# Graph attention and routed feed-forward on one core: the value products one step later, three turned buffers, a ring of 39 rows

## The chip, the cores and the metric

The kernel runs on one core of one Trainium2 chip. A core has a matrix engine (TensorE, PE in the profile; its weight loads are listed as PEld), three engines for elementwise work (VectorE or DVE, ScalarE or ACT, GpSimd or POOL), a sequencer that issues plain transfers (SyncE or SP), and 16 DMA engines that serve all queues. Each engine works through its own list of instructions in order; the lists meet only at semaphores. PSUM is where the matmuls write, SBUF is the working memory. The metric is the device time of one execution in microseconds (us); lower is better.

## The reference, cut to what matters

```
h = layernorm(x)                                   # x: 4096 x 512, adj: 4096 x 4096, about 4 ones in a row
q, k, v = h @ Wq.T + bq, h @ Wk.T + bk, h @ Wv.T + bv
z = (q @ k.T) / sqrt(512) * adj;  z[z == 0] = -10000
x = x + relu(softmax(z, axis=1) @ v)
h = layernorm(x)
light = gelu(rms(h) * gl @ w1l + b1l) @ w2l + b2l                       # all 4096 tokens
pick 512 tokens by 50 steps of coordinate descent on h @ routing_token
heavy = gelu(rms(h[picked]) * gh @ w1h + b1h) @ w2h + b2h               # the picked tokens
out = x + light, plus heavy * score at the picked tokens
```

## The kernel before, in words

The program has three stages with barriers between them. `scan_and_project` reads the adjacency matrix, lists the few ones of each row and writes two tables to HBM: the normalised rows (y) and the queries with the key matrix already folded in (q). `attend_listed` does the attention on the listed neighbours alone, and `feed_forward` does the rest.

In `attend_listed` the 4096 tokens are sorted by their number of neighbours into 32 tiles of 128. A tile has 2 to 16 neighbour slots (`K_OF`): in groups of four tiles 4 4 3 3, 7 6 5 4, 8 6 5 3, 16 2 2 2, 16 2 2 2, 8 6 5 3, 7 6 5 4, 4 4 3 3, in all 160 slots. Tile u and its group g = u // 4 go through these operations:

- POOL gathers the tile's own q and y rows (`own_src`) and, for each slot, 128 neighbour rows of 512 floats (`y_src`, a ring of `RING` rows; the slots are numbered c = 0 to 159, slot c lies in place c % RING). The gathers are issued in 32 pieces, a quarter of a group's slots each. A gather into a used place waits until the mix of the tile that held it is done (`mix_done`).
- DVE takes the dot product of own query and neighbour row, slot by slot (`dots`, piece p in step p), and once for each group the softmax: `maxima` and `weights`.
- ACT makes a diagonal matrix of the weights of each slot (`diagonals`), and PE adds up the neighbours' rows with them (`mix_rows`, `u_bank`, two passes of 512 columns for a slot, both float32).
- ACT copies the mix out (`leave_mix`), PE turns it in four blocks (`turn_mix`, into the single bank `t_bank`), ACT copies the upper half of its digits (`high_mix`) and DVE the lower (`low_mix`) into `mix_t`, and PE multiplies with the value matrix in 12 products and one for the bias (`values`, `o_bank`). `turn_mix` of the next tile may not write into `t_bank` before `low_mix` has read it.
- ACT takes the relu (`leave_values`), DVE adds the residual row (`residual`, x1) and the routing dot product (`routes`), ACT the sum of squares; for each group DVE works out the norms in a chain of 17 small operations (`gains`), and then ACT normalises (`norms`), PE turns (`turn_y2`), ACT and DVE copy out, and SP stores (`x1tab`, `y2ttab`).

The order of all this is written out by hand. Every engine runs the same loop over steps; in step s it handles tile s - lag of each operation, with the lags `OWN, MIX, TURN_MIX, VALUES, NORM, TURN_Y2, LEAVE_Y2`. Within a step PE does `values`, `turn_mix`, `turn_y2`, `mix_rows`; DVE does, where a group begins, `maxima` and `weights`, then `dots`, `gains` (for a group, in the step in which its first tile has the lag `NORM`), `residual`, `low_mix`, `low_y2`, `routes`; ACT does `leave_mix`, `exps`, `diagonals`, `leave_values`, `high_mix`, `rest_rows`, `high_y2`, `squares`, `norms`, `own_rows`. A group begins in the steps 4, 8, ... 32 (lag `MIX` = 4).

Of the kernel before, what the change touches and what calls it, by code (L numbers as in the profile page):

```python
# [7 lines left out]
ALU = mybir.AluOpType  # L8
ACT = mybir.ActivationFunctionType
AX_X = mybir.AxisListType.X  # L10
F32 = mybir.dt.float32
F16 = mybir.dt.float16
# [3 lines left out]
P = 128  # L16
# [5 lines left out]
NT = N // P  # L22
KC = D // P
# [64 lines left out]
def wait(eng, sem, value):  # L88

    if value > 0:  # L90
        eng.wait_ge(sem, value)
# [23 lines left out]
def prefix_classes(pe, keep, ps, h):  # L115
    flat = keep["ranking"]["hot"][:, :, :].rearrange("p c i -> p (c i)")
    pe.matmul(ps[:, 0, :], keep["before"][:, :], flat, start=True, stop=True)
    return pe.matmul(ps[:, 1, :], keep["ones16"][:, :], flat, start=True, stop=True)
# [593 lines left out]
                    queries(t)  # L712


RING = 41
QR, XR, X1R, QP = 5, 5, 5, 8
DIAGS = 19
JUNK = 2
LEAD = 4
OWN, MIX, TURN_MIX, VALUES, NORM, TURN_Y2, LEAVE_Y2 = 2, 4, 5, 6, 10, 11, 11  # L720
OVER_STEP = 3
FIRST_SCATTER, SCATTERED = GROUP, 2
RSQRT_GUESS = 0x5F3759DF
NEWTON = 3
LAST_STEP = NT + 12


def at(step, lag):

    return step - lag if 0 <= step - lag < NT else None  # L730
# [27 lines left out]
def attend_listed(nc, keep, rtok, qytab, ranktab, nattab, x1tab, y2ttab, sem):  # L758
# [5 lines left out]
    with ExitStack() as ctx:  # L764
        def sb(name, shape, dt):
            return ctx.enter_context(nc.sbuf_tensor(name, shape, dt))

        def pb(name, shape, dt):
            return ctx.enter_context(nc.psum_tensor(name, shape, dt))

        def sems(*names):
            return [sem(n) for n in names]

        w = keep["ranking"]
        rk, idx, valid = keep["rk"], keep["idx"], keep["valid"]
        y_src = sb("y_src", [P, RING, D], F32)
        own_src, x_tok = sb("own_src", [P, QR, 2, D], F32), sb("x_tok", [P, XR, D], F32)
# [4 lines left out]
        rr, rr_t = sb("rr", [P, GROUP, 32], F16), sb("rr_t", [32, 2, GROUP, P], F16)  # L782
        diag = sb("diag", [P, DIAGS, P], F32)
        mix = sb("mix", [P, 2, D], F32)
        mix_t = sb("mix_t", [P, 2, KC, 2, P], F16)
        val = sb("val", [P, 2, D], F32)
        x1 = sb("x1", [P, X1R, D], F32)
        square_junk = sb("square_junk", [P, D], F32)
# [9 lines left out]
        t_bank = pb("t_bank", [P, KC, P], F32)  # L798
        o_bank = [pb(f"o_bank{b}", [P, D], F32) for b in range(2)]
# [14 lines left out]
        diag_ready, mix_done, mix_left, mt_full, mt_high, mt_low = sems(  # L814
            "diag_ready", "mix_done", "mix_left", "mt_full", "mt_high", "mt_low")
        o_full, o_left, x1_ready, mean_ready, squared = sems("o_full", "o_left", "x1_ready", "mean_ready", "squared")
# [3 lines left out]
        with nc.Block() as block:  # L820
            @block.sync
            def _(sp):
# [10 lines left out]
                sp.dma_start(rk[:, HALF:NT, :].rearrange("p b n -> p (b n)"), rank_halves[1]).then_inc(rk_in, 16)  # L833
                for step in range(LAST_STEP):
                    if at(step, VALUES) is not None:
# [9 lines left out]
            def _(pool):  # L845
# [9 lines left out]
                def gather(p):  # L855
                    wait(pool, dots_done, PIECE0[max(0, p - QP + 1)])
                    for c in piece(p):
                        u = TILE_OF[c]
                        n = c - CHUNK0[u]
                        if opens(c):  # L860
                            gather_own(u, p)
                        if c >= RING and (c == PIECE0[p] or TILE_OF[c - RING] != TILE_OF[c - RING - 1]):
                            pool.wait_ge(mix_done, TILE_OF[c - RING] + 1)
                        pool.indirect_dma_start(out=y_src[:, c % RING, :], out_offset=None, in_=qy_rows,  # L864
                                                in_offset=bass.IndirectOffsetOnAxis(ap=idx[:, u, n:n + 1], axis=0)
# [16 lines left out]
            @block.tensor  # L882
            def _(pe):
                ident, ident16 = keep["ident"], keep["ident16"]
                pe.wait_ge(class_ready, 1)
                prefix_classes(pe, keep, rank_bank, 1).then_inc(prefixed, 1)

                def turn_rest(g):
                    pe.wait_ge(rr_ready, g + 1)
                    wait(pe, rr_left, g)  # L890
                    for r in range(GROUP):
                        last = pe.transpose(rr_bank[:, r, :], rr[:, r, :], ident16[:, :])
                    last.then_inc(rr_full, 1)

                def mix_rows(u):
                    b = u % 2
                    if u % GROUP == 0:
                        turn_rest(u // GROUP)
                    wait(pe, mix_left, u - 1)
                    for n in range(K_OF[u]):  # L900
                        if n == 0 or n == K_OF[u] // 2:
                            pe.wait_ge(diag_ready, 2 * u + 1 + (n > 0))
                        pe.matmul(u_bank[b][:, :], diag[:, (CHUNK0[u] + n) % DIAGS, :], y_src[:, (CHUNK0[u] + n) % RING, :],  # L903
                                  start=(n == 0), stop=False, skip_group_check=True)
                    pe.wait_ge(rr_left, u // GROUP + 1)
                    pe.matmul(u_bank[b][:, :], rr_t[:, u // GROUP % 2, u % GROUP, :], keep["ym"][:, :], start=False, stop=True,
                              skip_group_check=True).then_inc(mix_done, 1)

                def turn_mix(u):
                    pe.wait_ge(mix_left, u + 1)  # L910
                    wait(pe, mt_low, u)
                    for k in range(KC):
                        last = pe.transpose(t_bank[:, k, :], mix[:, u % 2, k * P:(k + 1) * P], ident[:, :])
                    last.then_inc(mt_full, 1)

                def values(u):
                    pe.wait_ge(mt_low, u + 1)
                    wait(pe, o_left, u - 1)
                    for k in range(KC):
                        for e, f in PASSES:  # L920
                            pe.matmul(o_bank[u % 2][:, :], mix_t[:, u % 2, k, e, :], keep["wv"][:, k, f, :],  # L921
                                      start=(k == 0 and e + f == 0), stop=False)
                    pe.matmul(o_bank[u % 2][:, :], keep["c64"][:, :], keep["bvw"][:, :], start=False, stop=True).then_inc(o_full, 1)

                def turn_y2(u):
                    pe.wait_ge(y2_ready, u + 1)
                    wait(pe, y2_low, u - 1)
                    if u == 0:
                        pe.wait_ge(filed, 1)
                    for k in range(KC):  # L930
                        last = pe.transpose(y2_bank[u % 2][:, k, :], y2[:, u % 2, k * P:(k + 1) * P], ident[:, :])
                    last.then_inc(y2_full, 1)

                for step in range(LAST_STEP):
                    if at(step, VALUES) is not None:
                        values(step - VALUES)
                    if at(step, TURN_MIX) is not None:
                        turn_mix(step - TURN_MIX)
                    if at(step, TURN_Y2) is not None:
                        turn_y2(step - TURN_Y2)  # L940
                    if at(step, MIX) is not None:
                        mix_rows(step - MIX)
                    if step == OVER_STEP + 1:
                        pe.wait_ge(over_ready, 1)
                        pe.matmul(over_bank, keep["ones"][:, :], w["over"][:, 0:1], start=True, stop=True).then_inc(over_sum, 1)

            @block.scalar
            def _(act):
# [31 lines left out]

                def high_mix(u):
                    act.wait_ge(mt_full, u + 1)
                    wait(act, o_full, u - 1)
                    act.activation(mix_t[:, u % 2, :, 0, :], t_bank[:, :, :], ACT.Copy).then_inc(mt_high, 1)

                def leave_values(u):
                    act.wait_ge(o_full, u + 1)
# [19 lines left out]

                for step in range(LAST_STEP):
                    if at(step, TURN_MIX) is not None:
# [21 lines left out]
            def _(dve):  # L1031
# [19 lines left out]
                def dots(p):  # L1051
                    dve.wait_ge(y_in[p % QP], gathered(p))
                    wait(dve, routed, p - VALUES)
                    for c in piece(p):
                        u = TILE_OF[c]
                        n = c - CHUNK0[u]
                        wait(dve, dots_done, c - JUNK + 1)
                        dve.tensor_tensor_reduce(out=dot_junk[:, c % JUNK], in0=own_src[:, u % QR, 0], in1=y_src[:, c % RING],  # L1058
                                                 scale=1.0, scalar=rk[:, TILES[u], SHIFT:SHIFT + 1], op0=ALU.mult, op1=ALU.add,
# [27 lines left out]

                def low_mix(u):
                    dve.wait_ge(mt_high, u + 1)
                    dve.tensor_tensor(mix_t[:, u % 2, :, 1, :], t_bank[:, :, :], mix_t[:, u % 2, :, 0, :], ALU.subtract).then_inc(mt_low, 1)  # L1090

                def residual(u):
                    dve.wait_ge(o_left, u + 1)
# [46 lines left out]
                dve.wait_ge(ranked, 1)  # L1140
                for step in range(LAST_STEP):
                    if at(step, MIX) is not None and (step - MIX) % GROUP == 0:
# [931 lines left out]
```

## Time and profile before

| | us |
|---|---|
| median of 3 runs (875.55, 880.21, 880.56) | 880.21 |
| the profiled execution's own time | 879.01 |
| its span from the first to the last instruction | 877.3 |
| attention: first gather issued to last turn of the normalised rows | 268.48 to 640.27 |
| mean granted TensorE clock, as a share of full speed | 0.887 |

The profile shows one execution. A timeline row has the start in us from the span's beginning, the length, the engine, the line, what is written and read, and in brackets how long the engine stood idle before it and whose end let it go on; a row without brackets followed the one before it at once. Neighbouring instructions of a kind are merged (x12 is twelve of them). A window row has the busy time of each engine in a stretch. The sum of a prediction for this kernel stands against the profiled execution's 879.01 us, 1.2 us under the median.

### The profile page before, as it was taken

The numbers are of one execution on the slowest core, as the hardware profiler recorded it, in microseconds if no ns is written. First come the engines' busy times: TensorE is split into PE (matmuls) and PEld (weight loads), VectorE is DVE, ScalarE is ACT, GpSimd is POOL, SyncE is SP. The second block draws the span as 40 slices with busy tenths as digits, with TensorE's granted clock in tenths as the row PEclk, the third lists the DMA queues.
The fourth block names the chain that finished last, engine by engine and source line by source line (L and its number), as shares of the span: only waits on it lengthen the run. The fifth ranks groups of instructions, "written<-read, shape, count | busy, mean of one in ns | idle before, by whom it ended". The sixth has DMA issues, their size and how long they took to land. (4 is left out here: it accounts for less than half of the span.)

```text
span 877.3 us, 10487 instructions
## 1 busy us (share of the span) xinstructions
PE 672.3 (77%) x3209; PEld 324.2 (37%) x3209; DVE 575.4 (66%) x1686; ACT 467.0 (53%) x719; POOL 432.8 (49%) x422
## 2 busy tenths in 40 slices
PE   5667566756870267869997989999549989699896
PEld 2323233333330123324443434444225545244342
DVE  4897785778975545468858598764525489657500
ACT  3778697966890134436747366767527570027300
POOL 2245467578625777777767477573100034441000
PEclk9867888979795587989998999999859998899999
DMA  9999999999965655589988588711258757762000
GB/s 339 398 410 400 343 353 392 413 365 411 374 239 179 212 182 176 175 269 274 272 260 267 185 278 270 242 51 73 96 193 289 247 170 247 237 212 91 1 24 25
DMA packets 82822, 211.22 MB, mean 241 GB/s; under 512 B 13125, under 2 KB 14149, under 8 KB 82761
## 3 DMA queue, kind: packets, MB, share of 16 engines
q1 hardware_dynamic: 59784, 139.60, 43.2%
q0 software_dynamic: 22976, 70.90, 26.3%
q8 instruction: 28, 0.46, 0.2%
q14 instruction: 34, 0.27, 0.1%
HBM read 166.85 MB, written 43.61 MB: 240 GB/s over the span
## 5 line engine op out<-in xcount | busy, mean ns | idle before, releaser
L864 POOL DMA_INDIRECT y_src<-qytab,idx x160 | 164.8, 1030 | 56.7 <-issue 47.2
L452 DVE FIND_INDEX8 raw<-ones,adj_sb 128x8 uint32<-128x1032 f32 x128 | 154.5, 1225 | 0.0
L903 PE MATMUL u_bank<-y_src,diag 128*128 128x512 f32 x320 | 147.7, 610 | 3.4 <-ACT diag L965 3.4
L1058 DVE CUSTOM_DVE_ANT_0 dot_junk<-own_src,y_src,rk 128x512 f32<-128x512 f32 x160 | 110.5, 750 | 53.4 <-DMA y_src<-qytab,idx 51.6
L564 ACT ACTIVATE counted_junk<-adj_sb 128x4096 f16<-128x4096 uint32 x32 | 115.9, 3621 | 14.6 <-DMA adj_sb<-in_adj 14.6
L921 PE MATMUL o_bank<-wv,mix_t 128*128 128x512 f16 x384 | 100.4, 418 | 29.6 <-DVE mix_t L1090 29.6
L687 PE MATMUL ps_q<-m_hl,y_t 128*128 128x512 f16 x384 | 103.8, 410 | 12.6 <-ACT q L581 6.6
L903 PEld LDWEIGHTS u_bank<-y_src,diag 128*128 128x128 f32 x320 | 59.9, 195 | 68.4 <-issue 67.8
L386 POOL TENSOR_SCALAR y<-xg,mv,rstd 128x512 f32<-128x512 f32 x32 | 66.5, 2078 | 31.8 <-DMA qytab<-y 27.7
L1615 POOL DMA_INDIRECT out<-res,tok x32 | 31.9, 995 | 97.1 <-DVE res L1678 95.0
L667 PE MATMUL ps_t<-ident,y_rows 128*128 128x128 f16 x256 | 23.9, 249 | 62.8 <-POOL y_rows L391 62.7
L921 PEld LDWEIGHTS o_bank<-wv,mix_t 128*128 128x128 f16 x384 | 37.5, 105 | 82.8 <-DVE mix_t L1090 32.1
L391 POOL TENSOR_TENSOR y_rows<-y,y_rows 128x512 f16<-128x512 f32 x32 | 37.1, 1159 | 46.6 <-ACT y_rows L570 46.6
L1097 DVE CUSTOM_DVE_ANT_0 x<-val,x_tok 128x512 f32<-128x512 f32 x32 | 22.2, 694 | 55.7 <-ACT val L989 51.6
L965 ACT ACTIVATE diag<-ident,z 128x128 f32<-128x128 f32 x160 | 49.9, 389 | 12.0 <-DVE z L1082 12.0
L575 ACT ACTIVATE y_t<-ps_t 128x1024 f16<-128x1024 f16 x32 | 32.8, 1026 | 39.5 <-PE ps_t L667 39.4
L2005 PE MATMUL ps_h<-res,w1l_hl 128*128 128x512 f16 x192 | 50.3, 387 | 2.4 <-DMA res<-y2ttab 2.4
L2022 PE MATMUL ps_o<-w2l_hl,g_hl 128*128 128x512 f16 x192 | 51.9, 394 | 0.0
L851 POOL DMA_INDIRECT own_src<-qytab,tok x32 | 33.3, 1040 | 37.2 <-POOLq L84 15.4
L878 POOL DMA_INDIRECT nattab<-shares,tok x32 | 32.4, 1011 | 37.7 <-DVE shares L1126 28.6
L687 PEld LDWEIGHTS ps_q<-m_hl,y_t 128*128 128x128 f16 x384 | 31.5, 101 | 41.1 <-issue 17.2
L994 ACT ACTIVATE square_junk<-x,mean_neg 128x512 f32<-128x512 f32 x32 | 23.0, 720 | 43.6 <-DVE mean_neg L1100 43.4
(339 smaller groups left out, 1222.8 us busy)
## 6 DMA issues: line engine op xcount, KB each, us to landing
adj_sb<-in_adj SPq DMA_DIRECT2D x32, 2048.0 KB, 11.7
xg<-in_x SPq DMA_DIRECT2D x8, 1024.0 KB, 13.4
qytab<-y SPq DMA_DIRECT2D x32, 256.0 KB, 11.2
qytab<-q SPq DMA_DIRECT2D x32, 256.0 KB, 11.1
x1tab<-x SPq DMA_DIRECT2D x32, 256.0 KB, 4.5
y2ttab<-y_t SPq DMA_DIRECT2D x32, 256.0 KB, 3.9
res<-y2ttab SPq DMA_DIRECT2D x8, 1024.0 KB, 5.6
res<-x1tab SPq DMA_DIRECT2D x8, 1024.0 KB, 6.1
```

The source lines that it names most:

```text
L386: pool.tensor_scalar(y32[:, t % 4], xg[:, g % 2, s], mv[:, g % 2, s, 0:1], rstd[:, g % 2, s:s + 1], ALU.subtract, ALU.mult).then_inc(y_rea ...
L391: pool.tensor_tensor(y_rows[:, t % 3, 1, :], y32[:, t % 4], y_rows[:, t % 3, 0, :], ALU.subtract).then_inc(rows_low, 1)
L452: last = dve.max_index(raw[:, t // GROUP % 2, t % GROUP, r * FIRST:(r + 1) * FIRST], ones8[:, :], adj_sb[:, t % ADJ, r, :])
L564: act.activation(counted_junk[:, :].rearrange("p (r j) -> p r j", r=SEGS), adj_sb[:, t % ADJ, :, 0:SEG].bitcast(U32), ACT.Sign, accum_out= ...
L687: pe.matmul(ps_q[t % 2][:, :], y_t[:, t % 3, e, c, :], m_hl[:, c, f, :], start=(c == 0 and e + f == 0), stop=False, skip_group_check=True)
L864: pool.indirect_dma_start(out=y_src[:, c % RING, :], out_offset=None, in_=qy_rows, in_offset=bass.IndirectOffsetOnAxis(ap=idx[:, u, n:n + ...
L903: pe.matmul(u_bank[b][:, :], diag[:, (CHUNK0[u] + n) % DIAGS, :], y_src[:, (CHUNK0[u] + n) % RING, :], start=(n == 0), stop=False, skip_gr ...
L921: pe.matmul(o_bank[u % 2][:, :], mix_t[:, u % 2, k, e, :], keep["wv"][:, k, f, :], start=(k == 0 and e + f == 0), stop=False)
L965: ins = act.activation(diag[:, (CHUNK0[u] + n) % DIAGS, :], keep["ident"][:, :], ACT.Copy, scale=z[:, u, n:n + 1])
L1058: dve.tensor_tensor_reduce(out=dot_junk[:, c % JUNK], in0=own_src[:, u % QR, 0], in1=y_src[:, c % RING], scale=1.0, scalar=rk[:, TILES[u], ...
L2005: last = pe.matmul(ps_h[2 * (g % 2) + c][:, :], w1l_sb[:, e, k, c * P:(c + 1) * P], y_in_t[g % 2][:, :, k, f, :], start=(k == 0 and e + f ...
L2022: last = pe.matmul(ps_o[t % 2][:, :], g_hl[:, g, e, c, s * P:(s + 1) * P], w2l_sb[:, f, c, :], start=False, stop=(c == HIDDEN - 1 and e == 1))
```

## The change

`VALUES` grows from 6 to 7, so `values`, `leave_values`, `residual`, `squares`, `routes` and the store of x1 of a tile come one step later, two steps after its `turn_mix` in place of one. `NORM`, `TURN_Y2` and `LEAVE_Y2` grow by one with it, and the loop has one more step (45 for 44). The turned mix gets three buffers in place of two, since it lies a step longer, the own x rows six in place of five, and the ring of gathered rows shrinks from 41 places to 39 to make room. No instruction is added or taken away.

```diff
-RING = 41
-QR, XR, X1R, QP = 5, 5, 5, 8
+RING = 39
+QR, XR, X1R, QP = 5, 6, 5, 8
+MT = 3
 DIAGS = 19
-OWN, MIX, TURN_MIX, VALUES, NORM, TURN_Y2, LEAVE_Y2 = 2, 4, 5, 6, 10, 11, 11
+OWN, MIX, TURN_MIX, VALUES, NORM, TURN_Y2, LEAVE_Y2 = 2, 4, 5, 7, 11, 12, 12
-LAST_STEP = NT + 12
+LAST_STEP = NT + LEAVE_Y2 + 1
-        mix_t = sb("mix_t", [P, 2, KC, 2, P], F16)
+        mix_t = sb("mix_t", [P, MT, KC, 2, P], F16)
                 def high_mix(u):
                     act.wait_ge(mt_full, u + 1)
-                    wait(act, o_full, u - 1)
-                    act.activation(mix_t[:, u % 2, :, 0, :], t_bank[:, :, :], ACT.Copy).then_inc(mt_high, 1)
+                    wait(act, o_full, u - MT + 1)
+                    act.activation(mix_t[:, u % MT, :, 0, :], t_bank[:, :, :], ACT.Copy).then_inc(mt_high, 1)
```

`values` and `low_mix` take `u % MT` for `u % 2` in the same way. The lines after the new line 718 are numbered one higher than before.

The first place is DVE between the dot products of step 15 and the maxima of step 16, where the group of the first 16-slot tile begins. Before it reads (L1058 dots, L1097 and L1100 residual, L1090 low_mix, L1131 low_y2, L1106 routes, L1067 and L1068 maxima):

```order
L1058 ISA dot_junk,z<-own_src,y_src,rk 128x512
L1058 ISA z 128x1
L1097 ISA x,sum_x<-val,x_tok 128x512
L1097 ISA sum_x 128x1
L1100 TENSOR_SCALAR mean_neg<-sum_x 128x1
L1090 TENSOR_TENSOR mix_t<-t_bank,mix_t 128x4x128
L1131 TENSOR_TENSOR y_t<-y_bank,y_t 128x4x128
L1106 ISA dot_junk,dot<-x,rt_row 128x512
L1106 ISA dot 128x1
L1067 TENSOR_TENSOR z<-z,valid 128x4x16
L1068 TENSOR_SCALAR fill<-z 128x64
```

The dot products run straight into the residual; the chain of `gains` of this group (L1115 to L1126) stands a step earlier, before the residual of step 14.

On DVE in the same place, the change has (every line one higher; L1125 to L1127 are the end of the chain of `gains`, whose 17 operations follow the last dot product of step 15):

```order
L1125 SCALAR_TENSOR_TENSOR alpha<-rstd 128x4
L1126 TENSOR_TENSOR shift<-mean_neg,alpha 128x4
L1127 SCALAR_TENSOR_TENSOR shares<-off,rstd 128x4
L1098 ISA x,sum_x<-val,x_tok 128x512
L1098 ISA sum_x 128x1
L1101 TENSOR_SCALAR mean_neg<-sum_x 128x1
L1091 TENSOR_TENSOR mix_t<-t_bank,mix_t 128x4x128
L1132 TENSOR_TENSOR y_t<-y_bank,y_t 128x4x128
L1107 ISA dot_junk,dot<-x,rt_row 128x512
L1107 ISA dot 128x1
L1068 TENSOR_TENSOR z<-z,valid 128x4x16
```

The chain of `gains` now lies in the step 4k + 3, the last one before the maxima of a group, and no longer in the step 4k + 2.

The second place is PE at the end of the attention, from the mix of the last tile on (u_bank, L903). Before it reads:

```order
L903 MATMUL u_bank1<-y_src,diag 128x512 x3
L906 MATMUL u_bank1<-ym,rr_t 128x512
L921 MATMUL o_bank0<-wv,mix_t 128x512 x12
L923 MATMUL o_bank0<-bvw,c64 128x512
L913 MATMUL t_bank<-ident,mix 128x128 x4
L931 MATMUL y2_bank1<-ident,y2 128x128 x4
L921 MATMUL o_bank1<-wv,mix_t 128x512 x12
L923 MATMUL o_bank1<-bvw,c64 128x512
L931 MATMUL y2_bank0<-ident,y2 128x128 x4
```

Two tiles' value products (o_bank) follow the last mix; the second is the last tile's.

On PE, the change has in that place:

```order
L904 MATMUL u_bank1<-y_src,diag 128x512 x3
L907 MATMUL u_bank1<-ym,rr_t 128x512
L922 MATMUL o_bank1<-wv,mix_t 128x512 x12
L924 MATMUL o_bank1<-bvw,c64 128x512
L914 MATMUL t_bank<-ident,mix 128x128 x4
L932 MATMUL y2_bank0<-ident,y2 128x128 x4
L922 MATMUL o_bank0<-wv,mix_t 128x512 x12
L924 MATMUL o_bank0<-bvw,c64 128x512
L932 MATMUL y2_bank1<-ident,y2 128x128 x4
L922 MATMUL o_bank1<-wv,mix_t 128x512 x12
L924 MATMUL o_bank1<-bvw,c64 128x512
L932 MATMUL y2_bank0<-ident,y2 128x128 x4
```

Three tiles' value products follow the last mix, with one more turn of a normalised tile between them.

## Rows read from the trace of the kernel before

**Rows 1.** Page, costliest groups: busy us, mean ns, idle before, releaser.
```profile
L921 PE MATMUL o_bank<-wv,mix_t 128*128 128x512 f16 x384 | 100.4, 418 | 29.6 <-DVE mix_t L1090 29.6
```
**Rows 2.** Windows of 15 us: busy us (instructions) by engine, PEclk, DMA, GB/s.
```profile
465.00:480.00 15.00, 13.09 (x50) 6.32 (x49) 13.13 (x49) 11.13 (x30) 11.65 (x12) 0.84 0.82 274
570.00:585.00 15.00, 15.00 (x61) 7.25 (x60) 10.54 (x40) 9.50 (x22) 11.65 (x12) 1.00 0.12 38
```
**Rows 3.** Timeline of POOL: first gather, last of piece 15, three of piece 19.
```profile
268.48 1.09 POOL L851 DMA_INDIRECT own_src<-qytab,tok  x1 [15.37 <-POOLq L84]
...
415.13 0.95 POOL L864 DMA_INDIRECT y_src<-qytab,idx  x1 [0.30 <-issue]
...
442.49 1.04 POOL L864 DMA_INDIRECT y_src<-qytab,idx  x1 [0.30 <-issue]
...
448.94 0.94 POOL L864 DMA_INDIRECT y_src<-qytab,idx  x1 [2.82 <-PE u_bank L906]
...
452.69 1.07 POOL L864 DMA_INDIRECT y_src<-qytab,idx  x1 [0.30 <-issue]
```
**Rows 4.** Tile y_src: the gathers' time from issue to landing.
```profile
DMA to landing us min/median/max: 3.3/4.5/9.5
```
**Rows 5.** Timeline of DVE, steps 11 and 15: residual, first dot, residual, maxima.
```profile
388.78 0.69 DVE L1097 CUSTOM_DVE_ANT_0 x<-val,x_tok 128x512 f32<-128x512 f32 x1 [2.71 <-DMA x1tab<-x]
...
421.08 0.75 DVE L1058 CUSTOM_DVE_ANT_0 dot_junk<-own_src,y_src,rk 128x512 f32<-128x512 f32 x1 [0.47 <-DMA y_src<-qytab,idx]
...
426.01 0.69 DVE L1097 CUSTOM_DVE_ANT_0 x<-val,x_tok 128x512 f32<-128x512 f32 x1 [0.79 <-ACT val L989]
...
428.61 0.22 DVE L1067 TENSOR_TENSOR z<-z,valid 128x64 f32<-128x64 f32 x1
```
**Rows 6.** Timeline of DVE, steps 17 to 20, from residual to weights.
```profile
452.25 0.69 DVE L1097 CUSTOM_DVE_ANT_0 x<-val,x_tok 128x512 f32<-128x512 f32 x1 [8.18 <-ACT val L989]
...
458.44 0.22 DVE L1115 SCALAR_TENSOR_TENSOR off<-mean_neg,rt_sum,dot 128x4 f32<-128x4 f32 x1
...
461.77 0.69 DVE L1097 CUSTOM_DVE_ANT_0 x<-val,x_tok 128x512 f32<-128x512 f32 x1
...
464.59 0.75 DVE L1058 CUSTOM_DVE_ANT_0 dot_junk<-own_src,y_src,rk 128x512 f32<-128x512 f32 x1
...
474.13 0.23 DVE L1082 TENSOR_TENSOR z<-z,rden 128x64 f32<-128x64 f32 x1
```
**Rows 7.** Timeline of PE: value products (L921), mixes (L903), turns (L931).
```profile
390.32 5.30 PE L921 MATMUL o_bank<-wv,mix_t 128*128 128x512 f16 x12 [5.25 <-DVE mix_t L1090]
...
397.32 7.13 PE L903 MATMUL u_bank<-y_src,diag 128*128 128x512 f32 x16
...
434.38 13.97 PE L903 MATMUL u_bank<-y_src,diag 128*128 128x512 f32 x32 [1.16 <-ACT diag L965]
...
463.31 4.20 PE L921 MATMUL o_bank<-wv,mix_t 128*128 128x512 f16 x12 [3.00 <-DVE mix_t L1090]
...
470.82 2.76 PE L921 MATMUL o_bank<-wv,mix_t 128*128 128x512 f16 x12
...
476.98 3.48 PE L903 MATMUL u_bank<-y_src,diag 128*128 128x512 f32 x5 [1.68 <-ACT diag L965]
...
520.12 7.11 PE L903 MATMUL u_bank<-y_src,diag 128*128 128x512 f32 x16 [0.51 <-ACT diag L965]
...
621.78 2.76 PE L921 MATMUL o_bank<-wv,mix_t 128*128 128x512 f16 x12 [1.34 <-DVE mix_t L1090]
...
624.60 0.60 PE L931 MATMUL y_bank<-ident,y 128*128 128x128 f32 x4
```
**Rows 8.** Timelines of DVE, ACT and PE around the group of step 28.
```profile
548.77 0.73 DVE L1097 CUSTOM_DVE_ANT_0 x<-val,x_tok 128x512 f32<-128x512 f32 x1 [1.11 <-ACT val L989]
...
554.16 2.15 ACT L965 ACTIVATE diag<-ident,z 128x128 f32<-128x128 f32 x7 [1.22 <-DVE z L1082]
...
555.92 6.28 PE L903 MATMUL u_bank<-y_src,diag 128*128 128x512 f32 x14
```

More of the change, by code:

```diff
@@ L920, in values @@
                         for e, f in PASSES:
-                            pe.matmul(o_bank[u % 2][:, :], mix_t[:, u % 2, k, e, :], keep["wv"][:, k, f, :],
+                            pe.matmul(o_bank[u % 2][:, :], mix_t[:, u % MT, k, e, :], keep["wv"][:, k, f, :],
                                       start=(k == 0 and e + f == 0), stop=False)
@@ L1089, in low_mix @@
                     dve.wait_ge(mt_high, u + 1)
-                    dve.tensor_tensor(mix_t[:, u % 2, :, 1, :], t_bank[:, :, :], mix_t[:, u % 2, :, 0, :], ALU.subtract).then_inc(mt_low, 1)
+                    dve.tensor_tensor(mix_t[:, u % MT, :, 1, :], t_bank[:, :, :], mix_t[:, u % MT, :, 0, :], ALU.subtract).then_inc(mt_low, 1)
                 def residual(u):
```

## The prediction, made before the change was run

> **What bounds the kernel now.** The list of costly groups comes first: PE stands idle for 29.6 us ahead of the value products, waiting for the lower half of the turned mix from DVE [rows 1]. That is the wait that the change takes away, so the question is how much of it lies on the path that sets the end. The chain of waits reaches back only to the barrier after the attention, so I followed the timelines of POOL, DVE and PE through the attention. It has three parts with three different bounds.
>
> *Until about 425 us the gathers.* POOL issues from 268.48 on without a wait, one gather after the other with 0.30 us between, to the last gather of piece 15 at 415.13 [rows 3]. The dots of step 15 start at 421.08 after a wait for just that transfer [rows 5]. Most of the 29.6 us lie here, 5.25 us of it in the row at 390.32 [rows 7], and cost nothing: the first mix of 16 slots at 434.38 needs the softmax of step 16, and this needs those dots.
>
> *From 434.38 to 520.12 DVE, in turn with one mix.* A group 16 2 2 2 goes: mix of 16 slots on PE, value products, relu, residual on DVE at 452.25 after 8.18 us of waiting, and then DVE without any wait to the end of the weights at 474.13 [rows 6], diagonals, next mix of 16 slots at 476.98 [rows 7]. The gap of 3.00 us before the value products at 463.31 lies inside this stretch, in which PE waits for DVE and not DVE for PE. It occurs twice, once in each such group.
>
> *From 520.12 PE.* No PE row between 520.12 and 621.78 has a wait before it, PE is busy for all 15 us of 570 to 585 at granted clock 1.00 while DVE is for 10.54 [rows 2, 7].
>
> **The change, part by part.** All sums stand against the profiled execution: 879.01 us, of which 877.3 are the span; the median of the three runs, 880.21, is 1.2 above it.
>
> 1. *The gaps before the value products.* In the first two parts: nothing, for the reasons above. What is late next is `turn_mix`: it may not write the single turn bank before `low_mix` of the tile before has read it, and it follows the value products directly, so PE can run ahead of DVE by the 2.8 us of one value step and no more. The one gap on the path is the last, 1.34 us at 621.78 [rows 7], which the products of the tile before will fill: **-1.34**.
>
> 2. *One step more.* From the mix at 520.12 on PE sets the pace, and from there to the last tile's products it has one value step and one turn more to do than before; in exchange it did less earlier, where it only waited. The value step takes 2.82 us (621.78 to 624.60) and the turn at most 0.60, less where it overlaps its neighbours [rows 7]: **+3.3** (3.2 to 3.4). The turns, norms and stores behind the last products keep their distances.
>
> 3. *The norms' chain on DVE.* `gains` takes 3.33 us (458.44 to 461.77) [rows 6]. Before, it stood a step ahead of a wait for the transfer, which hid it at the first 16-slot group. Now it stands between the dots of step 15 and the maxima. Those dots end 0.79 us before the residual at 426.01, so at 425.2; with 3.33 us of chain, and from the residual to the maxima the 2.60 us as now (426.01 to 428.61), the maxima begin at 431.1 in place of 428.61 [rows 5], +2.5. The relu that the residual waits for is then ready, so the 0.79 us go. To this I add 0.5: in step 11 the wait of 2.71 us for an x1 store goes (one fewer store is due) but 3.33 us of the same chain come [rows 5], so the mix now at 397.32 starts no later, but the slow products at 390.32 (5.30 us, against 2.76 at 470.82 [rows 7]) have moved into PE's wait and the slowness falls on that mix; some of these 2.5 us reach the dots of step 15 through the residuals. **+3.0** (bounds 1 and 4.1). Between 452.25 and 474.13 the chain only changes its place among work that is all there anyway: 0.
>
> 4. *The same chain at step 28.* PE's mix at 555.92 has no wait; the diagonals for it begin at 554.16 and three of seven must be there, about 0.9 us, so 0.8 us are to spare. DVE waited 1.11 us before the residual at 548.77 and will have 3.33 us more to do [rows 8]: 3.33 - 1.11 - 0.8, **+1.4** (0 to 2.2). At step 32 the waits are long enough to cover it.
>
> 5. *PE's clock.* At granted clock 0.84 in 465 to 480 [rows 2], after gaps, the same twelve products take 4.20 us (after 3.00 idle) or 5.30 (after 5.25) where they take 2.76 without one; five passes of the mix take 3.48 after 1.68 us idle, where 32 take 13.97, 0.44 each, so 1.3 lost [rows 7]. These rows are the two levels, 1.2 and 2.4 GHz, in changing shares. When PE no longer stops at 463.31, it comes to the next group's begin earlier by those 3.00 us and by the 1.4 of slowness (4.20 less 2.76), and idles there for some 6 us in place of 1.7. I take the largest loss seen, 2.5, in place of 1.3 for the mix at 476.98, **+1.2** (0 to 1.2), and for the mix at 520.12, which now starts after 0.51 us idle and at full rate, **+2.2** (0 to 2.5). Both mixes are on the path. At 434.38 PE arrives about as late as now, 0.
>
> 6. *The ring of 39.* The gather at 442.49 and the next but one now wait too for the mix that ends just before 448.94, as one already does; the piece's last gather then leaves at 456.5 for 452.69 (+3.8) [rows 3]. With 4.5 us to land [rows 4] it is there at 461. The dots that need it start at 464.59 and, with the chain gone from step 18, could start at 461.3 [rows 6]: **+0.4** for both groups (0 to 2). The gathers before these find the mix that their new place asks for already done.
>
> 7. *What else moves.* The x1 stores and the turned rows' stores on SP, the own rows on ACT and the gathers of own rows keep their distance to what frees them, since x has six buffers for five: 0. Nothing waits behind the third mix buffer: 0.
>
> Sum: -1.34 + 3.3 + 3.0 + 1.4 + 1.2 + 2.2 + 0.4 = +10.2, so **889.2**, I say **889**.
>
> The weighed rule. The rows above show that a gap moved is a slow start moved. The Trainium skill, "TensorE: Matmul & The Clock Gate", section "HAM oscillation — how this bites in real kernels", says that waits between bursts of matmuls drop PE to half its clock, so that each burst begins slow, and that a loop which keeps PE fed keeps it fast. It speaks for this change if the gaps really go; by my reading of rows 7 they gather at the groups' begins. If they went, the result would be that of the second rival below.
>
> **The rivals.**
>
> *Faster: PE, not DVE, sets the two 16-slot groups.* Then the two gaps of 3.00 us and their slow products (4.20 less 2.76) come off the path, -8.9, with -1.34 and the +3.3 of the extra step: 872.1. It decides if DVE, after the residual that waits for the mix (452.25), meets another wait before the weights. For it: the gaps stand in PE's rows with DVE named. Against: no DVE row from 452.25 to 474.13 waits [rows 6]. Chance 0.07.
>
> *The clock stays up.* Then the two terms of part 5 go, and the 1.3 us now lost at 476.98 come back: 889.2 - 3.4 - 1.3 = 884.5. For it: rows at full rate after short gaps, as at 434.38 after 1.16 [rows 7]. Against: the idle time has to lie somewhere while DVE sets the pace. Chance 0.25.
>
> *The ring holds the gathers too long.* If they take the 9.5 us of the slowest to land [rows 4] and not 4.5, the dots now at 464.59 start at 466 and not at 461.3, 4.7 us late, and those of the second such group as long: 889.2 - 0.4 + 9.4 = 898.2. Against: the DMA engines are at 0.82 there, not full [rows 2]. Chance 0.08.
>
> *It does not do what it says.* The wait goes from the value products to the turn behind them, and the extra step is paid by slack that I have not seen: 879. Chance 0.08.
>
> **How the numbers follow.** The forecast has 0.52 and its own range of 885 to 893. The range that should hold the time 8 times in 10 leaves out the first rival, the far end of the ring's and a little of the forecast's ends: 880 to 895. The runs before differ by 0.6% among themselves, so about 1% is what can be told from no change; 1% over 880.21 is 889.0, just where the forecast lies. Faster by over 1%: the first rival, 0.07. Slower by over 1%: the ring's 0.08 and the upper half of the forecast, with a little more since the runs' median lies 1.2 above the execution that the sum starts from, 0.30, together 0.38. Within 1%: the other part of the forecast, 0.22, the second rival's 0.25 and the last one's 0.08, 0.55.
>
> **What would show it.** After the change: no wait before the value products, but one before `turn_mix`; the maxima before the first 16-slot mix at about 431 to 432 and this mix at 437; 22 us of DVE without a wait between the residual and the weights of the next group, the second 16-slot mix at about 480 and slow for longer; the 8-slot mix now at 520.12 at 524 to 525 and slow; PE without a wait from there to the last products except for about 1 us at step 28, and these products ending some 10 us later than 624.6. I am wrong if the mix now at 520.12 starts earlier than 520, which only a DVE with waits to lose could bring, or if DVE waits for gathers from 455 on.

## The result, and the profile after

The changed kernel takes **889.12 us** (median of four runs, 887.76 to 890.28), the kernel before 877.88 (four runs, 874.33 to 880.56): ratio **1.013**, 95% interval 1.0089 to 1.017. It is slower by 1.3%. The profiled execution of the changed kernel is its fastest run, 887.76 us with a span of 886.0, 8.7 above the span before.

The page's groups of the two products (busy us, mean ns of one, idle before) show what moved. The row of [rows 1] has lost its whole wait and 12 us of busy time, and the mixes, 147.7 us before, have grown by 10:

```profile
L904 PE MATMUL u_bank<-y_src,diag 128*128 128x512 f32 x320 | 157.8, 644 | 4.0 <-ACT diag L966 4.0
...
L922 PE MATMUL o_bank<-wv,mix_t 128*128 128x512 f16 x384 | 88.4, 380 | 0.0
```

The list of PE's waits (us in total, times, longest) has the wait again, one operation later, at the turn of the mix:

```profile
PE t_bank L914 <- ACT mix L980: 24.6, 6, 9.0
```

The first gather [rows 3] leaves 2.89 us later in this execution, because the stage before was longer. All later times are to be read against that:

```profile
271.37 1.09 POOL L852 DMA_INDIRECT own_src<-qytab,tok  x1 [15.37 <-POOLq L84]
...
455.36 0.94 POOL L865 DMA_INDIRECT y_src<-qytab,idx  x1 [11.66 <-PE u_bank L907]
...
463.36 1.04 POOL L865 DMA_INDIRECT y_src<-qytab,idx  x1 [0.30 <-issue]
```

The last row is the last gather of piece 19, 10.67 us later than in [rows 3]; behind the wait for the mix stand two gathers and one own gather more. DVE meets it as 0.57 us. DVE's timeline through the same places as [rows 5] and [rows 6] (start, length, idle before), from the first dot of step 15 on:

```profile
423.38 0.75 DVE L1059 CUSTOM_DVE_ANT_0 dot_junk<-own_src,y_src,rk 128x512 f32<-128x512 f32 x1
...
427.42 0.21 DVE L1116 SCALAR_TENSOR_TENSOR off<-mean_neg,rt_sum,dot 128x4 f32<-128x4 f32 x1
...
430.74 0.69 DVE L1098 CUSTOM_DVE_ANT_0 x<-val,x_tok 128x512 f32<-128x512 f32 x1
...
433.35 0.22 DVE L1068 TENSOR_TENSOR z<-z,valid 128x64 f32<-128x64 f32 x1
...
458.66 0.69 DVE L1098 CUSTOM_DVE_ANT_0 x<-val,x_tok 128x512 f32<-128x512 f32 x1 [9.88 <-ACT val L990]
...
468.11 0.75 DVE L1059 CUSTOM_DVE_ANT_0 dot_junk<-own_src,y_src,rk 128x512 f32<-128x512 f32 x1 [0.57 <-DMA y_src<-qytab,idx]
...
472.16 0.22 DVE L1116 SCALAR_TENSOR_TENSOR off<-mean_neg,rt_sum,dot 128x4 f32<-128x4 f32 x1
...
480.99 0.22 DVE L1083 TENSOR_TENSOR z<-z,rden 128x64 f32<-128x64 f32 x1
```

The chain (427.42 to 430.74) stands between dots and maxima, and from 458.66 to 480.99 DVE waits only those 0.57 us, where it waited for nothing before [rows 6]. PE's timeline, against [rows 7] and [rows 8]:

```profile
398.41 8.99 PE L904 MATMUL u_bank<-y_src,diag 128*128 128x512 f32 x16 [0.30 <-ACT diag L966]
...
437.02 0.40 PE L893 MATMUL rr_bank<-ident,rr 128*32 128x128 f16 x4 [1.19 <-DVE rr L1087]
439.10 15.67 PE L904 MATMUL u_bank<-y_src,diag 128*128 128x512 f32 x32 [1.68 <-ACT diag L966]
...
472.48 2.76 PE L922 MATMUL o_bank<-wv,mix_t 128*128 128x512 f16 x12
...
479.17 0.66 PE L914 MATMUL t_bank<-ident,mix 128*128 128x128 f32 x4 [3.71 <-ACT mix L980]
...
481.76 0.60 PE L893 MATMUL rr_bank<-ident,rr 128*32 128x128 f16 x4 [1.50 <-DVE rr L1087]
483.84 15.81 PE L904 MATMUL u_bank<-y_src,diag 128*128 128x512 f32 x32 [1.47 <-ACT diag L966]
...
527.18 9.45 PE L904 MATMUL u_bank<-y_src,diag 128*128 128x512 f32 x16 [0.30 <-ACT diag L966]
...
566.22 0.40 PE L893 MATMUL rr_bank<-ident,rr 128*32 128x128 f16 x4 [1.08 <-DVE rr L1087]
566.84 6.25 PE L904 MATMUL u_bank<-y_src,diag 128*128 128x512 f32 x14 [0.22 <-ACT diag L966]
...
634.42 2.75 PE L922 MATMUL o_bank<-wv,mix_t 128*128 128x512 f16 x12
637.01 0.38 PE L924 MATMUL o_bank<-bvw,c 128*128 128x512 f16 x1
637.31 0.66 PE L932 MATMUL y_bank<-ident,y 128*128 128x128 f32 x4
```

Value products at their 2.76 us, and three mixes of 15.67, 15.81 and 9.45 us behind idle time, with a fourth of 8.99 us at 398.41, in the part that the gathers bound. The windows (busy us by engine, granted clock, DMA) say the same: 465 to 480, at 0.84 in [rows 2], is now at 1.00, and the stretch with the gaps and the begin of the mix at 0.77.

```profile
465.00:480.00 15.00, 11.29 (x52) 5.33 (x50) 13.64 (x54) 8.27 (x17) 11.65 (x12) 1.00 0.84 268
475.00:490.00 15.00, 8.32 (x25) 3.92 (x23) 12.90 (x47) 11.71 (x30) 11.77 (x11) 0.77 0.79 247
```

### The profile page after: what moved, and what is told of

It reads as the page before. It is cut to its first block and busy times, and to the rows that moved or that the text cites. A ratio compares the mean times of both kernels' runs of the same rounds, so it can differ in the third digit from the quotient of the medians.

```text
span 886.0 us, 10485 instructions
## 1 busy us (share of the span) xinstructions
PE 673.6 (76%) x3209; PEld 325.7 (37%) x3209; DVE 578.3 (65%) x1686; ACT 466.8 (53%) x719; POOL 430.3 (49%) x422
## 3 DMA queue, kind: packets, MB, share of 16 engines
q1 hardware_dynamic: 59784, 139.60, 42.6%
## 5 line engine op out<-in xcount | busy, mean ns | idle before, releaser
L904 PE MATMUL u_bank<-y_src,diag 128*128 128x512 f32 x320 | 157.8, 644 | 4.0 <-ACT diag L966 4.0
L904 PEld LDWEIGHTS u_bank<-y_src,diag 128*128 128x128 f32 x320 | 63.9, 208 | 75.8 <-issue 75.5
L922 PE MATMUL o_bank<-wv,mix_t 128*128 128x512 f16 x384 | 88.4, 380 | 0.0
L1098 DVE CUSTOM_DVE_ANT_0 x<-val,x_tok 128x512 f32<-128x512 f32 x32 | 22.1, 690 | 62.2 <-ACT val L990 61.6
L922 PEld LDWEIGHTS o_bank<-wv,mix_t 128*128 128x128 f16 x384 | 35.1, 98 | 44.6 <-issue 6.8
L980 ACT ACTIVATE mix<-u_bank 128x512 f32<-128x512 f32 x32 | 18.8, 588 | 59.0 <-PE u_bank L907 59.0
## 6 DMA issues: line engine op xcount, KB each, us to landing
qytab<-q SPq DMA_DIRECT2D x32, 256.0 KB, 10.7
```

What stands on the lines that cost most here:

```text
L922: pe.matmul(o_bank[u % 2][:, :], mix_t[:, u % MT, k, e, :], keep["wv"][:, k, f, :], start=(k == 0 and e + f == 0), stop=False)
```

## The laps

To compare runs I cut each profiled execution at DVE's maxima (the rows `z<-z,valid` of steps 16, 20, 24, 28), the begin of the last value products, the last `shares` row of the chain, and DVE's first work after the attention (`s_part`). `shares` is what the norms' chain hands to POOL, which scatters it to a table in HBM. Differences of starts, in us; e1 to e5 are the experiments below:

| from - to | before | changed | e1 | e2 | e3 | e4 | e5 |
|---|---|---|---|---|---|---|---|
| first gather - step 16 | 160.1 | 162.0 | 160.6 | 161.4 | 161.3 | 158.8 | 163.3 |
| step 16 - 20 | 42.6 | 44.7 | 42.7 | 44.2 | 40.4 | 40.6 | 43.4 |
| step 20 - 24 | 44.3 | 44.5 | 42.7 | 42.7 | 39.3 | 41.0 | 42.7 |
| step 24 - 28 | 35.9 | 40.4 | 35.9 | 37.9 | 35.9 | 35.8 | 38.0 |
| step 28 - last products | 70.4 | 71.4 | 70.4 | 69.7 | 70.5 | 72.1 | 71.4 |
| last products - last shares | 8.9 | 8.9 | 8.9 | 11.1 | 13.6 | 11.1 | 8.9 |
| last shares - first work after | 18.4 | 18.5 | 18.2 | 18.3 | 18.3 | 18.5 | 18.3 |
| first work after - end | 228.3 | 224.3 | 227.3 | 226.3 | 228.3 | 225.7 | 227.8 |

Changed less before: +1.9, +2.1, +0.2, +4.5, +1.1, 0, +0.1 make +9.9 in the attention; +2.9 before it and -4.0 after it lie in stages that the change does not touch: over the thirteen traces the first gather leaves at 268.2 to 272.9, and the stage behind takes 224.3 to 229.6.

## The experiments

Times are medians; each ratio is to the runs of the kernel before on the same chip, with its 95% interval.

**e1: the ring alone.**

```diff
-RING = 41
+RING = 39
```

> The kernel before with a ring of 39 rows in place of 41, nothing else. My step (ring +0.4, only where the dots come earlier than now): the gather that now leaves at 452.69 leaves 3.8 us later and lands at about 461, while the dots that need it start at 464.59, so no change, 878 (within 1 us). Rival (the ring holds the gathers too long): DVE waits for gathers before the dots of steps 19 and 23, +2 to +9 us, 880 to 887.

Measured 878.58, ratio 0.9986 (0.9962 to 1.001): no difference beyond the noise, and no lap of the attention longer by more than 0.5 us. By itself the ring shows no cost.

**e2: the change without its values half.**

```diff
-RING = 41
-QR, XR, X1R, QP = 5, 5, 5, 8
+RING = 39
+QR, XR, X1R, QP = 5, 5, 6, 8
-... VALUES, NORM, TURN_Y2, LEAVE_Y2 = ... 6, 10, 11, 11
+... VALUES, NORM, TURN_Y2, LEAVE_Y2 = ... 6, 11, 12, 12
```

(here and below, the loop's length follows `LEAVE_Y2`)

> As the ring of 39, and with norms and turned rows one step later (10, 11, 11 become 11, 12, 12; one more x1 buffer for it), the value products left where they were. This is the change without its values half. My terms: chain between the dots of step 15 and the maxima +3.0, the same at step 28 +1.4, one more turn of y2 on PE +0.4, and one more turned tile after the last products, at the 2.5 us that such a turn takes there: 878 + 7.3 = 885. By the rival that the step of the value products makes the whole loss (clock, extra products) and the chain hides elsewhere: 878 to 881 (the last turn alone).

Measured 885.89, ratio 1.0089 (1.0058 to 1.0119): the time expected, but not from the terms that I gave. Against e1 the laps are longer by 0.8 to step 16, where I gave 3.0, by 1.5 to step 20, where I gave nothing, by 2.0 to step 28, of which 0.7 comes back, and by 2.2 after the last products. The lap to step 16 varies by 2.5 us among traces with the same order of work there, so that one pair tells little of it. The 1.5 is a wait for the ring: the dots of step 19, which in the kernel before start behind the chain, now come before it and reach the ring's late gather. DVE's timeline of e2:

```profile
465.40 0.75 DVE L1058 CUSTOM_DVE_ANT_0 dot_junk<-own_src,y_src,rk 128x512 f32<-128x512 f32 x1 [1.74 <-DMA y_src<-qytab,idx]
```

**e3: the chain behind the weights.**

```diff
-QR, XR, X1R, QP = 5, 5, 5, 8
+QR, XR, X1R, QP = 5, 5, 7, 8
-... VALUES, NORM, TURN_Y2, LEAVE_Y2 = ... 6, 10, 11, 11
+... VALUES, NORM, TURN_Y2, LEAVE_Y2 = ... 6, 12, 13, 13
```

(with the ring of 39)

> As the ring of 39, with norms and turned rows two steps later than before (12, 13, 13; two more x1 buffers), value products left where they were. The chain of 3.33 us now stands behind the weights, ahead of the 8 to 10 us for which DVE waits for the 16-slot mix. If the chain is on the path wherever it stands between that wait and the next maxima (part 3), it leaves the path in both groups that follow a 16-slot mix: -6.7, and +0.8 for two turns on PE, +5.0 for two more turned tiles after the last products: 877. If the chain hides beside other work anyway: no -6.7, 884.

Measured 876.81, ratio 0.9996 (0.9975 to 1.0017). The two laps behind a 16-slot mix shrink by 2.2 and 3.4 against e1, 5.7 together where 6.7 was expected; the rest goes to the gather that the dots of step 19 now wait for, 1.27 us. After the last products 4.7 are lost again. So the chain is on DVE's path wherever it stands between that mix and the next maxima, and off it in front of the mix. DVE in e3, where the chain (437.96) now runs ahead of the wait for the mix, which was 8.18 us in [rows 6] and is 6.32:

```profile
437.96 0.22 DVE L1115 SCALAR_TENSOR_TENSOR off<-mean_neg,rt_sum,dot 128x4 f32<-128x4 f32 x1
...
454.62 0.69 DVE L1097 CUSTOM_DVE_ANT_0 x<-val,x_tok 128x512 f32<-128x512 f32 x1 [6.32 <-ACT val L989]
```

**e4: e3 with the later value products.**

```diff
-QR, XR, X1R, QP = 5, 6, 5, 8
-MT = 3
+QR, XR, X1R, QP = 5, 6, 6, 8
+MT = 2
-... VALUES, NORM, TURN_Y2, LEAVE_Y2 = ... 7, 11, 12, 12
+... VALUES, NORM, TURN_Y2, LEAVE_Y2 = ... 7, 12, 13, 13
```

(against the changed kernel)

> The changed kernel with norms and turned rows one step later again (12, 13, 13), an x1 buffer more and two turned mix buffers in place of three, ring 39. Against the run with norms at 12 it differs by the later value products (and an x buffer) alone. My terms for that: last gap -1.3, one value step more +2.8, clock +3.4, ring +0.4, one turned tile less after the last products -2.5: 2.8 above that run, about 880. Against the changed kernel: chain off the path at steps 15, 19 and 23 and at 28, -3.3 x 3 -1.4 and +2.9 for the later turns, 8.5 faster than 889. If the third mix buffer matters, PE waits before the turns of the mix and the time is above 882.

Measured 876.81, ratio 0.999 (0.9963 to 1.0017): level with e3, where I expected 2.8 more; a difference under some 2.5 us would not show. From step 16 on the laps give +0.2, +1.7 (the second 16-slot mix takes 15.67 and not 13.97), 0.0, +1.6 and -2.5; the lap to step 16 is 2.5 shorter, within its scatter. PE has no wait before its value products here and the lap from step 16 to 20 is no shorter than in e3: in the 16-slot groups PE's gaps before the value products were not on the path. The third turned buffer is not needed, since PE turns a new mix only after the products that free the old one.

**e5: PE kept busy.**

```diff
+WARM = (12, 16, 20)
...
+    def warm(u, n):
+        if u in WARM:
+            wait(pe, mix_left, u - 1)
+            for _ in range(n):
+                pe.matmul(u_bank[u % 2][:, :], ident16[:, :], keep["wv"][:, 0, 0, :], start=True, stop=True, ...)
...
+        warm(u, 5)
         turn_rest(u // GROUP)
+        warm(u, 6 if K_OF[u] == 16 else 0)
...
+    warm(step - MIX, 10 if step - MIX > WARM[0] else 0)
     if at(step, TURN_MIX) is not None:
```

(against the changed kernel; `warm` issues products that nobody reads, the last line ten of them before the turn of the mix at tiles 16 and 20)

> The changed kernel with products that nobody reads (into the mix's own bank, which the first product of the mix then clears) where PE idles ahead of the two 16-slot mixes and the 8-slot mix after them: ten before the turn of the mix (not at the first), five before the turn of the rests, six before the diagonals (not at the third). If the slow starts of these mixes come from PE's idling (part 5), they take 14.0, 14.0 and 7.1 us and not 15.7, 15.8 and 9.5, and the kernel is 5.8 us faster than the changed one, 883. If the mixes are slow for another reason (gathers at the same time), or if waits for the dummy products cost as much, 889 or more.

Measured 885.49, ratio 1.0065 (1.0036 to 1.0093), some 4 to 6 us faster than the changed kernel: its slowest of eight runs, 886.97, is below the fastest of six of e8 (the changed lags with the old buffers, on the same chip), 888.48. PE's timeline shows all three mixes as long as at full rate:

```profile
439.99 13.97 PE L914 MATMUL u_bank<-y_src,diag 128*128 128x512 f32 x32 [0.28 <-ACT diag L977]
...
483.38 13.97 PE L914 MATMUL u_bank<-y_src,diag 128*128 128x512 f32 x32 [0.28 <-ACT diag L977]
...
524.89 7.10 PE L914 MATMUL u_bank<-y_src,diag 128*128 128x512 f32 x16 [0.51 <-ACT diag L977]
```

1.70, 1.84 and 2.35 us less, and the laps are shorter by 1.4, 1.8 and 2.3. With PE kept busy the slow starts go, and their loss was on the path: 0.3 of the 1.70 is taken back by the gather of step 19, which its dots now wait for by 0.91 us in place of 0.57. By the rule that the prediction weighed (the Trainium skill, "TensorE: Matmul & The Clock Gate", section "HAM oscillation — how this bites in real kernels"), bursts behind a wait begin slow; this pair of traces agrees, with 15.81 us behind idle time and 13.97 behind idle time filled. Not every wait does it, as the last section shows.

**e6 and e7: the end after the last products.** On ACT the norm of a tile is moved ahead of the copy of the turned rows of the tile before; e6 does it in e3, e7 in the kernel before.

```diff
+                    norms(step - NORM)
                     high_y2(step - LEAVE_Y2)
                     squares(step - VALUES)
-                    norms(step - NORM)
```

> The run with norms at 12 and value products where they were, and on ACT the norm of a tile ahead of the copy of the turned rows of the tile before it in each step. After the last products seven turns of y2 stood 2.5 us apart there, each a norm, a turn and a copy in a row; with the norm beside the turn they should stand about 1.5 apart: -5 to -6 against that run, 871. If the distance is set by something else (DVE's half of the copy, the clock of the turn), no change, 877.

> The kernel before with that swap on ACT alone: five turns after the last products, -4, 874. If nothing else moves, the distance to the run with norms at 12 and the swap is what the hidden chain is worth without the longer end: 6.7 less 0.8 less two turns at 1.5, about 3.

Measured 876.65, ratio 0.9982 (0.9957 to 1.0007), and 880.29, ratio 1.0011 (0.9984 to 1.0038): no gain shown in either, where 871 and 874 were expected. The turns did come closer (last products to last turn: 17.7 us in e6, 22.1 in e3), but the first work after the attention stayed 18.3 us behind the last `shares`. In e6 these `shares` come 1.7 us sooner after the last products than in e3, but in its trace the second 16-slot mix took 15.67 us and not 13.97.

**e8: the changed lags with the old buffers.**

```diff
-RING = 39
-QR, XR, X1R, QP = 5, 6, 5, 8
-MT = 3
+RING = 41
+QR, XR, X1R, QP = 5, 5, 5, 8
+MT = 2
```

> The changed kernel with its later steps, and all buffers as before: ring 41, five x buffers, two turned mix buffers. My part 6 and 7: the ring's wait of 0.57 us goes and nothing else, 888.5. Rival (the ring holds the gathers too long): 880. If the third mix buffer or the sixth x buffer is needed, slower than 889, with waits on ACT before the copies of the turned mix or on POOL for the own rows.

Measured 889.60, ratio 1.0125 (1.0092 to 1.0157): the changed kernel's time. The wait of 0.57 us is gone and the lap from step 16 to 20 is 44.3 for 44.7. The loss is in the lags; ring and buffers make no difference that these times show.

**e9 to e11: better versions.** e9 is e6 with the chain of the last group alone placed at once after the last residual; e10 adds three and six unread products ahead of the two 16-slot mixes; e11 is e10 with the later value products.

```diff
-                    if ... and (step - NORM) % GROUP == 0:
+                    if ... and (step - NORM) % GROUP == 0 and step < NT + NORM - GROUP:
                         gains((step - NORM) // GROUP)
...
                     if at(step, VALUES) is not None:
                         routes(step - VALUES)
+                    if step == NT - 1 + VALUES:
+                        gains(NG - 1)
```

> The run with norms at 12 and the swap on ACT, in which the chain of the last group alone comes at once after the last residual, and not behind two more turned tiles. In all six traces 13.1 us lie between POOL's last scatter of the shares and the first work after the attention, whatever the turns of y2 do, and those scatters wait for this chain. Then the swap was worth nothing because it did not move the chain, and here the chain ends about 4.5 us earlier, and the kernel with it: 872. If the turned rows and their stores set the end, 876.7 as there.

> The same, with three and six products that nobody reads ahead of the two 16-slot mixes, as in the run that had them in the changed kernel. Where the second of these mixes started slow (15.67 us), 1.7 us less; where it did not, nothing: 871, 872 at most. If the dummies delay the mix, above 872.

> The same again with the value products one step later (norms at 12, two turned mix buffers, six x buffers): the comparison of the lags without clock and without the longer end. What is left of the change's values half is one value step more on PE at the end, 2.8 and 0.4 less 1.3 for the last gap, as the laps of the earlier pair show (1.6): 872 to 873 beside 871. If the later products are worth something where the waits between values and mix are gone, below 870.

Measured 874.85, 873.05 and 872.91; ratios 0.9975 (0.9946 to 1.0005), 0.9945 (0.9915 to 0.9975) and 0.996 (0.993 to 0.9989). e10 and e11 beat the kernel before by about half a per cent, and with it the changed kernel; that e9 does better than the kernel before is not shown. Between e10 and e11 nothing can be told, so that no worth of the later value products shows even where PE is kept busy ahead of both mixes. In e9 the last products and the first work after the attention lie 27.8 us apart, for 30.2 in e6, 2.3 less where 4.5 was expected, with the distance from `shares` to that work at 18.6 (18.2 to 18.9 in all traces). DVE's timeline of e9, the end of the last chain and the first work after the attention:

```profile
622.66 0.15 DVE L1126 SCALAR_TENSOR_TENSOR shares<-off,rstd 128x4 f32<-128x4 f32 x1
...
641.23 0.19 DVE L1744 TENSOR_REDUCE s_part<-shares 128x1 f32<-128x32 f32 x1 [7.28 <-issue]
```

and POOL's, the last scatter of the shares and its first work of the next stage:

```profile
626.91 0.96 POOL L878 DMA_INDIRECT nattab<-shares,tok  x1 [0.30 <-issue]
...
638.45 0.20 POOL L1634 MEMSET eighths<- 128x128 f32 x1 [10.57 <-POOLq L84]
```

The scatter ends at 627.87; POOL goes on 10.6 us later, behind the barrier between the stages, and DVE 13.4 us later.

## Why the prediction was right, step by step

The time, the sign and the places were right: 9.9 us of the attention against a sum of 10.2. That the medians differ by 11.2 and the forecast of 889 is met so closely is in part luck, since the stages around scatter by some 5 us over the traces. The signs that the prediction named came as well: with the 2.89 us of the later first gather taken off, the maxima of step 16 begin at 430.5, the two 16-slot mixes at 436.2 and 481.0 and the 8-slot mix at 524.3, each within 1 us of what it said.

1. *Gaps before the value products* (-1.34) and 2. *one step more* (+3.3): 2.0 together. e2 and e3 have the extra turn already, so 1.5 of it stand against these: the lap from step 28 to the last products is 1.7 longer in the changed kernel than in e2, and 1.6 longer in e4 than in e3. Right within 0.2; the turn alone is in no run.
3. *The chain at step 15* (+3.0): dots to maxima grew from 7.53 [rows 5] to 9.97 us, +2.4 for the 2.5 I gave. The 0.5 for step 11 did not come, although the mix there did start slow (8.99 us for 7.13): the dots of step 15 began 0.6 earlier against the first gather, and the lap is +1.9. Over all traces, the four with the chain in this place have 161.4 to 163.3 us in this lap and the nine others 158.8 to 161.3, 2.6 apart in the mean. So the place is right and the size between 0.4 and 1.1 too large.
4. *The chain at step 28* (+1.4): PE waits 1.08 and 0.22 us there; by e2 +2.0 less the 0.7 that returns, 1.3. Right. In e4, without the chain there, the lap is 35.8.
5. *The clock.* 8-slot mix +2.2, measured 2.34: right. Second 16-slot mix +1.2: measured 0.14 (15.67 to 15.81); I had read its loss in the trace before as 1.3 from five passes, and all 32 show 1.70, so that little was left to lose. First 16-slot mix 0: measured +1.70 (13.97 to 15.67), wrong: PE now idles 1.19 and 1.68 us ahead of it, e8's took 15.67 as well, and e5's, with this time filled, 13.97. Idle time alone does not settle it, for e2's took 13.97 behind 0.88 and 1.68. The reading under this step was too simple as well: that the value products are slow after gaps and fast without one holds for the rows that I chose, but the same trace has a row with 3.18 us of idle time and full speed (last section). The three make 4.2 for my 3.4: the step as a whole holds, two of its three sizes do not.
6. *The ring* (+0.4): 0.57 at step 19, 0.4 by e8, nothing at step 23. Right.
7. *The rest* (0): e8 and e4 show it for the buffers, and the lap of 8.9 us from the last products to the last `shares`, the same in both kernels, for what lies behind the products.

The rivals: that PE sets the two groups falls with the result and with e4. That the clock stays up was priced at 884.5; e5 makes it so by force and takes 885.5. That the ring holds the gathers too long, as the cause of the loss, falls with e1 and e8, although its wait exists: e2 shows it at 1.74 us as soon as the chain no longer stands in front of those dots. That the change does nothing falls with the result.

Taken together against e1, whose mixes all run at full rate, the changed kernel's attention is 10.8 us longer up to the last products: 3.6 for the norms' lag (e2 less e1, the ring's wait with it), 5.5 for the clock (the three laps from step 16 to 28, the changed kernel less e5; with the lap to step 16, which is 1.3 longer in e5, it is 4.2) and 1.7 for the later value products. The medians give the norms' lag more (8.0 in e2, of which 2.2 are an end that the changed kernel does not have). What stays open is the clock's share in the kernel before: its second 16-slot mix took 15.67 us in the profiled execution and 13.97 in e1 to e3, 15.67 again in e6, and how often it does in unprofiled ones the runs do not show.

## What to carry to other kernels

A wait that looks large in a list can belong to the engine that is ahead. Ask what the late engine does meanwhile, and move its side work (here a chain of 3.33 us) in front of its own longest wait rather than give the early engine more to run ahead with. Here that took 5.7 us off two laps; the kernel as a whole was faster only with the end mended and PE kept busy as well (e10). A lag that is shared by several operations moves them all: look at which of them changes its side of a wait. And the wait that was saved for PE came back one operation later, with slow starts behind it, since PE was not the bound there.

## What was not expected of the hardware

The end of the attention goes with the last scatters of shares on POOL. In all thirteen traces 13.0 to 13.7 us lie between the end of the last one and DVE's first work of the next stage, whether PE's last turn begins 3.3 us after that end, as in the kernel before, or 0.6 us, as in e6 and e7. From e6 to e9, counted from the last products, the scatters end 2.6 us earlier and that work begins 2.3 us earlier, while the last turn moves by 0.4. POOL's own wait behind its last scatter is 10.2 to 10.7 us in every trace; what fills it no run shows.

The same 1.68 us of idle time before a 16-slot mix was followed by 13.97 us in e1 and by 15.67 in the kernel before. Within the trace of the kernel before, the value products took 2.77 us behind 3.18 us of idle time and 4.20 behind 3.00 [rows 7]. So whether work on PE starts slow is not told by the length of the last gap alone, and what else decides it stays open. The row of e1, and the one of the kernel before:

```profile
481.97 13.97 PE L903 MATMUL u_bank<-y_src,diag 128*128 128x512 f32 x32 [1.68 <-ACT diag L965]
```

```profile
377.46 2.77 PE L921 MATMUL o_bank<-wv,mix_t 128*128 128x512 f16 x12 [3.18 <-DVE mix_t L1090]
```
